# ScalarE and VectorE of an edge MLP work by unit, index lists come by DMA, and an attention sum gets four buffers of scaled rows

### What does this kernel compute?

```python
h = relu(layernorm(x))
# layer 0: an MLP on every edge, summed by target
ef = concatenate([h[src], h[dst]], axis=1)          # 206250 x 256
m = leaky_relu(layer_norm(ef @ w1 + b1, g1, be1), 0.2)
m = leaky_relu(layer_norm(m @ w2 + b2, g2, be2), 0.2)
x = x + segment_sum(m * edge_weight[:, None], dst, 6250)
...
# layer 2: attention; its last sum, by source, of weighted rows
weighted = alpha_mean[:, None] * h_proj[dst]
h_prime = segment_sum(weighted, src, 6250)
```

### Which lines change?

In the MLP:

- ScalarE no longer copies the indices. SyncE brings them with a DMA from the kept list, on one semaphore for each buffer, after the same wait for the unit two before.
- The root of the variances is taken once for a unit (8 columns) instead of once for each half (4 columns), in both layers; a half's squares now wait for the squares before them.
- The affine step of ScalarE, and on VectorE the scale of the first layer (`normal1`) and the leaky step (`leaky1`), are one instruction for a unit instead of two. Their waits are for the whole unit. TensorE's waits follow.

In the attention sum the scaled rows have R = 4 buffers instead of 2, so ScalarE may start scaling unit u when TensorE is done with unit u - 4 instead of u - 2; TensorE's loop is over four units instead of two.

```diff
--- before.py
+++ after.py
@@ -768,7 +768,7 @@
     with ExitStack() as ctx:
         m = Mem(nc, ctx, "sum_attention")
         data = m.sb("values", [P, R, S, C])
-        scaled = m.sb("values_scaled", [P, 2, S, C])
+        scaled = m.sb("values_scaled", [P, R, S, C])
         landed = [m.sem(f"landed{b}") for b in range(R)]
         scaled_ready, cleared, waited = m.sem("scaled_ready"), m.sem("cleared"), m.sem("waited")
         scatter = Scatter(nc, z, m, table, keyF, out, iota_in_psum=True, S=S)
@@ -788,10 +788,10 @@
             def _(act):
                 def scaling(u, b):
                     act.wait_ge(landed[b], (u - b) * (16 // R) + 16)
-                    if not peeled(u):
-                        act.wait_ge(scatter.unit_done, 2 * u)
+                    if not (isinstance(u, int) and u < R):
+                        act.wait_ge(scatter.unit_done, 2 * u - 2 * (R - 2))
                     for j in range(S):
-                        act.activation(scaled[:, b % 2, j, :], data[:, b, j, :], ACT.Copy,
+                        act.activation(scaled[:, b, j, :], data[:, b, j, :], ACT.Copy,
                                        scale=weightF[:, bass.ds(u * S + j, 1)]).then_inc(scaled_ready, 1)
                 in_rounds(act, scaling, NS, R)
 
@@ -810,7 +810,7 @@
                 def products(u, q):
                     scatter.tensor(pe, u * S, u * 4, lambda j: scaled[:, q, j, :],
                                    lambda j: pe.wait_ge(scaled_ready, u * S + (j + 1)))
-                in_rounds(pe, products, NS, 2)
+                in_rounds(pe, products, NS, R)
 
 
 class NodeNorm:
@@ -995,7 +995,7 @@
         m = Mem(nc, ctx, "mlp")
         ga = m.sb("ga", [P, 2, S, C])
         stage = m.sb("index_stage", [P, 2, S], I32)
-        staged, waited = m.sem("staged"), m.sem("waited")
+        staged, waited, indexed = [m.sem(f"staged{p}") for p in range(2)], m.sem("waited"), m.sem("indexed")
         y = m.sb("y", [P, 2, G, C])
         vT = m.sb("vT", [P, 2, G, P])
         zT = m.sb("zT", [P, 2, G, P])
@@ -1037,7 +1037,7 @@
                 pool.memset(z.SUM[:], 0.0).then_inc(cleared, 1)
 
                 def gathers(u, p):
-                    pool.wait_ge(staged, u + 1)
+                    pool.wait_ge(staged[p], parity_count(u, p))
                     pool.sem_inc(waited, 1)
                     for j in range(S):
                         pool.indirect_dma_start(ga[:, p, j, :], None, tabA,
@@ -1053,7 +1053,17 @@
                 sp.dma_start(rowsb[:, 0, :], g2.partition_broadcast(P)).then_inc(w_in, 16)
                 sp.dma_start(rowsb[:, 1, :], be2.partition_broadcast(P)).then_inc(w_in, 16)
                 sp.dma_start(rowsb[:, 2, :], b2.partition_broadcast(P)).then_inc(w_in, 16)
-                pairs(z, sp, lambda u, p: lookup.sync(sp, u, p, u_ready, 2), NS)
+
+                def indices(u, p):
+                    if not peeled(u):
+                        sp.wait_ge(u_ready, u * 2 - 2)
+                        sp.sem_inc(indexed, 1)
+                    sp.dma_start(stage[:, p, :], z.srcI[:, bass.ds(u * S, S)]).then_inc(staged[p], 16)
+
+                def lists(u, p):
+                    indices(u, p)
+                    lookup.sync(sp, u, p, u_ready, 2)
+                pairs(z, sp, lists, NS)
 
             @block.vector
             def _(dve):
@@ -1079,26 +1089,24 @@
                 dve.memset(ones16[:], 1.0).then_inc(w_ready, 1)
 
                 def normal1(u, p):
-                    dve.wait_ge(std1, u * 2 + 2)
+                    dve.wait_ge(std1, u + 1)
                     dve.reciprocal(rstd[:, :, 0, :], std[:, :, 0, :]).then_inc(r1, 1)
                     dve.wait_ge(r1, u + 1)
-                    for q in range(2):
-                        g = u * 2 + q
-                        if not opening(u):
-                            dve.wait_ge(t_ready, g - 1)
-                        dve.tensor_tensor(y[:, q, :, :], psU[:, q, :].rearrange("p (j f) -> p j f", j=G),
-                                          bcast(rstd[:, q, 0, :], C), ALU.mult).then_inc(y_ready, 1)
-
-                def leaky1(u, p, q):
-                    g = u * 2 + q
-                    dve.wait_ge(v_ready, g + 1)
                     if not opening(u):
-                        dve.wait_ge(h_ready, g - 1)
-                    dve.scalar_tensor_tensor(out=zT[:, q, :, :], in0=vT[:, q, :, :], scalar=SLOPE, in1=vT[:, q, :, :],
-                                             op0=ALU.mult, op1=ALU.max).then_inc(z_ready, 1)
+                        dve.wait_ge(t_ready, u * 2)
+                    dve.tensor_tensor(y[:], psU[:].rearrange("p q (j f) -> p q j f", j=G),
+                                      rstd[:, :, 0, :].unsqueeze(3).to_broadcast([P, 2, G, C]), ALU.mult
+                                      ).then_inc(y_ready, 2)
+
+                def leaky1(u, p):
+                    dve.wait_ge(v_ready, u + 1)
+                    if not opening(u):
+                        dve.wait_ge(h_ready, u * 2)
+                    dve.scalar_tensor_tensor(out=zT[:], in0=vT[:], scalar=SLOPE, in1=vT[:], op0=ALU.mult, op1=ALU.max
+                                             ).then_inc(z_ready, 2)
 
                 def normal2(u, p):
-                    dve.wait_ge(std2, u * 2 + 2)
+                    dve.wait_ge(std2, u + 1)
                     dve.reciprocal(rstd[:, :, 1, :], std[:, :, 1, :]).then_inc(r2, 1)
                     dve.wait_ge(r2, u + 1)
                     for q in range(2):
@@ -1121,27 +1129,25 @@
                 dve.wait_ge(cleared, 1)
                 scatter.start_vector(dve)
                 skewed(dve, NS, (normal1, 1), (lambda u, p: lookup.vector(dve, u, p), 0),
-                       (normal2, 2), (lambda u, p: leaky1(u, p, 0), 1), (lambda u, p: leaky1(u, p, 1), 1), (message, 2),
+                       (normal2, 2), (leaky1, 1), (message, 2),
                        (lambda u, p: scatter.vector(dve, u * S, u * 4), 3))
                 scatter.finish_vector(dve)
 
             @block.scalar
             def _(act):
-                def indices(u, p):
-                    if not peeled(u):
-                        act.wait_ge(u_ready, u * 2 - 2)
-                    act.activation(stage[:, p, :], z.srcI[:, bass.ds(u * S, S)], ACT.Copy).then_inc(staged, 1)
-
                 def root(u, q, layer, squares, var_sem, std_sem, used):
-                    g = u * 2 + q
+                    if q == 1 or not opening(u):
+                        act.wait_ge(var_sem, u * 2 + q)
                     for j in range(G):
                         ins = act.activation(junk[:, layer, j, :], squares[:, q, j, :], ACT.Square,
                                              accum_out=var[:, q, layer, j:j + 1])
                     ins.then_inc(var_sem, 1)
-                    act.wait_ge(var_sem, g + 1)
+                    if q == 0:
+                        return
+                    act.wait_ge(var_sem, u * 2 + 2)
                     if not opening(u):
                         act.wait_ge(used, u)
-                    act.activation(std[:, q, layer, :], var[:, q, layer, :], ACT.Sqrt, bias=z.eps[:], scale=1.0 / C
+                    act.activation(std[:, :, layer, :], var[:, :, layer, :], ACT.Sqrt, bias=z.eps[:], scale=1.0 / C
                                    ).then_inc(std_sem, 1)
 
                 def root1(u, p, q):
@@ -1153,13 +1159,11 @@
                     root(u, q, 1, psH, var2, std2, r2)
 
                 def affine1(u, p):
-                    for q in range(2):
-                        g = u * 2 + q
-                        act.wait_ge(t_ready, g + 1)
-                        if not opening(u):
-                            act.wait_ge(z_ready, g - 1)
-                        act.activation(vT[:, q, :, :], psT[:, q, :].rearrange("p (j e) -> p j e", j=G), ACT.Identity,
-                                       bias=cols[:, 1:2], scale=cols[:, 0:1]).then_inc(v_ready, 1)
+                    act.wait_ge(t_ready, u * 2 + 2)
+                    if not opening(u):
+                        act.wait_ge(z_ready, u * 2)
+                    act.activation(vT[:].rearrange("p q j e -> p (q j e)"), psT[:].rearrange("p q e -> p (q e)"),
+                                   ACT.Identity, bias=cols[:, 1:2], scale=cols[:, 0:1]).then_inc(v_ready, 1)
 
                 def weigh(u, p):
                     if not peeled(u):
@@ -1174,10 +1178,8 @@
                         act.sem_inc(weighted_ready, 1)
 
                 act.wait_ge(w_in, 6 * 16)
-                indices(0, 0)
-                indices(1, 1)
                 skewed(act, NS, (affine1, 1), (lambda u, p: root1(u, p, 0), 0), (lambda u, p: root2(u, p, 0), 1),
-                       (lambda u, p: root1(u, p, 1), 0), (lambda u, p: root2(u, p, 1), 1), (indices, -2), (weigh, 2))
+                       (lambda u, p: root1(u, p, 1), 0), (lambda u, p: root2(u, p, 1), 1), (weigh, 2))
 
             @block.tensor
             def _(pe):
@@ -1186,7 +1188,7 @@
```

(2 more changed lines are left out.)

### What did one profiled run look like?

How to read it: one execution, slowest core, us unless ns; L and a number is a source line. 1 busy time by engine, 2 the same in 40 slices (tenths; PEclk the granted TensorE clock), 3 DMA queues, 4 the chain that set the end, 5 groups by cost and what they waited for, 6 DMA issues and landing times. The chain is left out here.

```text
span 13164.7 us, 249756 instructions
## 1 busy us (share of the span) xinstructions
PE 7438.5 (57%) x53283; PEld 6638.2 (50%) x53485; DVE 6467.4 (49%) x18807; ACT 5700.8 (43%) x20909; POOL 8045.2 (61%) x8159
## 2 busy tenths in 40 slices
PE   5787777854444444444445985555552486444443
PEld 4666666644444444443335874444441386333343
DVE  6788787875555452222224883333334775222222
ACT  4777777753333330000004985555552375222222
POOL 4666676657777776777774006777773002777776
PEclk8999999976666666666667996777765798666666
DMA  2222222222222222222223223333338363222212
GB/s 68 59 61 60 58 61 59 60 60 77 78 77 78 76 75 58 52 52 51 52 52 62 75 72 102 104 102 103 101 103 67 93 167 97 52 52 52 52 52 57
DMA packets 911960, 950.69 MB, mean 72 GB/s; under 512 B 389311, under 2 KB 650396, under 8 KB 911772
## 3 DMA queue, kind: packets, MB, share of 16 engines
q0 software_dynamic: 260160, 534.29, 15.2%
q1 hardware_dynamic: 651740, 415.73, 13.0%
HBM read 813.62 MB, written 135.81 MB: 72 GB/s over the span
## 5 line engine op out<-in xcount | busy, mean ns | idle before, releaser
L656 POOL DMA_INDIRECT sum_sage_rows<-tabH,sum_sage_index_stage x3232 | 3059.2, 947 | 1172.0 <-issue 1005.3
L449 PE MATMUL sum_sage_acc<-sum_sage_rows,sum_sage_onehot 128*128 128x130 f32 (+1 forms) x8000 | 1725.1, 405 | 2097.6 <-DMA sum_sage_rows<-tabH,sum_sage_index_stage 2066.6
L449 PEld LDWEIGHTS sum_sage_acc<-sum_sage_rows,sum_sage_onehot 128*128 128x128 f32 x8000 | 1617.9, 310 | 2181.6 <-issue 2173.9
L1043 POOL DMA_INDIRECT mlp_ga<-tabA,mlp_index_stage x1616 | 1794.2, 1110 | 848.0 <-issue 478.5
L656 POOL DMA_INDIRECT sum_gcn_rows<-tabX,sum_gcn_index_stage x1616 | 1536.0, 951 | 1222.7 <-SPq L640 704.5
L414 DVE SCALAR_TENSOR_TENSOR sum_sage_onehot<-kept_dstF,kept_tile_base,sum_sage_iota_row 128x512 f32<-128x512 f32 x1000 | 734.7, 747 | 2488.3 <-PE sum_sage_acc L449 2436.8
L1823 POOL DMA_INDIRECT sorted_edges<-sort_record,sort_rank x1616 | 1575.4, 975 | 584.4 <-issue 486.8
L449 PE MATMUL sum_gcn_acc<-sum_gcn_rows_scaled,sum_gcn_onehot 128*128 128x128 f32 x4000 | 854.9, 403 | 1208.2 <-ACT sum_gcn_rows_scaled L678 1207.6
L449 PEld LDWEIGHTS sum_gcn_acc<-sum_gcn_rows_scaled,sum_gcn_onehot 128*128 128x128 f32 x4000 | 801.1, 307 | 1262.1 <-issue 1257.8
L414 DVE SCALAR_TENSOR_TENSOR sum_gcn_onehot<-kept_dstF,kept_tile_base,sum_gcn_iota_row 128x512 f32<-128x512 f32 x500 | 369.5, 747 | 1623.3 <-PE sum_gcn_acc L449 1621.4
L678 ACT ACTIVATE sum_gcn_rows_scaled<-sum_gcn_rows,kept_one_w 128x128 f32<-128x128 f32 x1616 | 494.1, 388 | 1500.9 <-DMA sum_gcn_rows<-tabX,sum_gcn_index_stage 1500.9
(11 more groups left out here) (409 smaller groups left out, 16763.8 us busy)
## 6 DMA issues: line engine op xcount, KB each, us to landing
sum_attention_values<-sorted_edges SPq DMA_DIRECT2D x101, 1024.0 KB
mlp_target_rows<-dst_row SPq DMA_DIRECT2D x202, 256.0 KB
sum_sage_source_rows<-src_row SPq DMA_DIRECT2D x202, 256.0 KB
sum_sage_rows<-tabH,sum_sage_index_stage POOLq DMA_INDIRECT x3232
query_sums_target_rows<-dst_row SPq DMA_DIRECT2D x202, 256.0 KB
sort_target_rows<-dst_row SPq DMA_DIRECT2D x202, 256.0 KB
sort_low_rows<-src_low_row SPq DMA_DIRECT2D x202, 256.0 KB
mlp_ga<-tabA,mlp_index_stage POOLq DMA_INDIRECT x1616
```

Source lines behind the costliest of these rows:

```text
L449: pe.matmul(self.acc[:, bank, 0:self.width], self.onehot[:, j, :], row(j), start=j == 0, stop=j == S - 1).then_inc(self.product_done, 1)
L656: pool.indirect_dma_start(data[:, q, j, 0:C], None, source, bass.IndirectOffsetOnAxis(ap=stage[:, q, j:j + 1], axis=0),).then_inc(landed[q ...
L1043: pool.indirect_dma_start(ga[:, p, j, :], None, tabA, bass.IndirectOffsetOnAxis(ap=stage[:, p, j:j + 1], axis=0),).then_inc(landed[p], 16)
```

### How fast was the old version?

| what | value |
|---|---|
| time, median of 3 | 13155.57 us (13146.71 to 13156.12) |
| profiled execution, its time | 13166.32 us |
| profiled execution, its span | 13164.7 us |
| mean granted TensorE clock | 0.741 of full speed |
| busy share PE / DVE / ACT / POOL | 57% / 49% / 43% / 61% |

### Faster or slower?

The kernel now needs 0.98% less time.

The changed kernel takes 13019.35 us (median of 3, 13015.21 to 13038.4) against 13155.57 us: a ratio of 0.9902, 95% interval 0.988 to 0.9925 (worked out over all runs, so not exactly the quotient of the two medians). The forecast was 12935 us. The time lies in the range, but the gain is 136 us where 220 us were expected.

The account below looks back on a forecast made before the run. The prediction took GpSimd's gathers to bound the MLP, with VectorE close behind. From 13156 us it took 210 us for the MLP and 10 us for the attention sum, giving about 12935 us, range 12850 to 13070 us.

Parts of the forecast that it names:

- this mechanism: MLP: ScalarE's index copy, ready early, stands behind the squares; GpSimd waits 369.5 us for it, in one case 6.43 us.
- The step on the latency of the DMA: MLP: SyncE's index DMA, issued when the buffer is free, lands after 2 to 3 us, so most long waits go.
- the size of the gain in the MLP: MLP: gathers set the pace, floor 2273 us; of GpSimd's 370 us of waiting, some 200 to 220 us gained.
- The step on the coarser handover: MLP: fewer roots and merged instructions save about 1 us a unit on ScalarE, 0.2 on VectorE; handover latency takes most back.
- The strongest way to a slower end: MLP: whole-unit handovers lengthen the ScalarE, VectorE and TensorE loop by 0.3 us a unit, giving 13215 us; chance of slower 0.07.
- The step on the attention sum: Attention sum: TensorE's 71.0 us wait looks like loading unit bounds, not lack of rows; gain 0 to 20 us.

### Why was the prediction right on the direction and too high on the gain?

Words used here: a unit is eight tiles of 128 edges, and the MLP runs over 202 of them. A step is the time from one of VectorE's first-layer reciprocals to the next, so one for each unit. Half clock is the time between 200 and 2600 us in which the clock records show TensorE at 0.5 (1.2 GHz).

**The main cause of the gain is that the index list no longer stands in ScalarE's order.** With the DMA for the lists alone, and everything else as before, the kernel took 13014.27 us against 13144.54 us, a ratio of 0.9899 (0.9883 to 0.9916); the whole change gave 0.9902 (0.988 to 0.9925). Where GpSimd had to wait, the first gather of a unit started 6.49 us (median) after its buffer was free before the change and 2.71 us after it. TensorE's wait for gathered rows fell from 136.6 to 7.4 us, and the MLP from 2679.1 to 2552.9 us. The prediction named this mechanism and forecast faster; that step was right.

**The step on the latency of the DMA was right.** It was estimated at 2 to 3 us, and from the free buffer to the first gather it measured 2.71 us (median over the 94 units whose gathers had to wait). The Trainium skill, "DMA: Bandwidth & Descriptors", section "Anatomy of one DMA — SWDGE (gpsimd) path", gives a DMA issued by GpSimd about 2 us of fixed cost; no row here splits the fixed cost of this one, which SyncE issued. The latency costs nothing here: with the lists fetched ahead of the free buffer the start came 0.83 us after it, and the kernel took 13022.41 us, the changed kernel's time.

**The step that failed is the size of the gain in the MLP.** The prediction took the gathers as what sets the pace, with a floor of 2273 us or 11.25 us a unit, and counted 200 to 220 us of GpSimd's 369.5 us of waiting for the lists as gained. That waiting fell only to 313.9 us and the stage gained 126 us: the mean step went from 13.11 to 12.48 us, not to near 11.25 us. Once the rows come in time VectorE sets the pace. The prediction had VectorE close behind at its mean of 10.2 us a unit and issue time on top, and missed that it gets its work in uneven steps. In the changed kernel 103 of 199 steps touch one node tile. They take 11.07 us at the median, and in them VectorE stands still for 1.35 us on average, of which it waits only 0.06 us for ScalarE's roots and 0.28 us for ScalarE's affine step. In 48 others VectorE makes a second pass in the sum (13.36 us), and in 48 more a second pass in the lookup (14.64 us), where it waits 2.95 us for TensorE to be done with the first. Three lines of VectorE's waits, 200 to 2600 us (engine, line, waited for: us in total, times, longest), the first of the kernel before, the others of the changed one:

```profile
DVE mlp_rstd L1083 <- ACT mlp_std L1144: 103.2, 54, 5.1
...
DVE mlp_target_onehot L346 <- PE mlp_psU L1204: 138.4, 93, 2.9
DVE mlp_rstd L1093 <- ACT mlp_std L1150: 3.2, 9, 0.6
```

Late rows reached VectorE as a wait for ScalarE's roots, and that is what went: 103.2 us before, 31.1 us with the DMA alone, 3.2 us with the whole change. What went was long steps and not the usual one: the steps with one tile fell from 11.90 to 10.98 us on average, but only from 11.28 to 11.07 us at the median. The wait for TensorE in the second lookup stayed. That the rest of GpSimd's waiting is slack was shown by fetching the lists ahead: 86 us less of it, and no change in time. Shorter steps on VectorE did change the time, by 35 us (next point).

**The step on the coarser handover was right in its net, and two runs split it.** The prediction said that fewer and larger instructions free time on ScalarE and VectorE and that whole-unit handovers give most of it back. Beside the DMA they gave back all of it: a ratio of 0.9902 for the whole change and 0.9899 without them. With VectorE's two instructions by half again and ScalarE left by unit, the kernel took 12987.21 us, a ratio of 0.9882 (0.9865 to 0.9898). So beside the DMA ScalarE's half of the merging earned 27 us (13014.27 to 12987.21 us) and VectorE's cost 35 us (13022.41 us, with the lists fetched ahead in the same job, to 12987.21 us). The loss shows on VectorE itself, 200 to 2600 us: merged, its scale and leaky step were busy for 471.2 us and it stood still for 78.0 us before them; in halves, with the DMA alone, it was 498.7 and 28.3 us. The strongest way to a slower end was that whole units lengthen the loop by 0.3 us over the pace before. That didn't come: alone, without the DMA, the work by unit was 56 us faster than the kernel before.

**Work by unit isn't only a cost, and this part stays partly open.** The roots, the affine step, the scale and the leaky step by unit, without the DMA, took 13088.59 us, a ratio of 0.9957 (0.994 to 0.9974), with TensorE still waiting 95.6 us for rows. One candidate is the clock. The three kernels with all of this merging have much less half clock in the MLP (75 to 85 us) than the kernel before and the one with the DMA alone (222 and 208 us). Two lines of the timeline, with the DMA alone:

```profile
1226.87 2.61 PE L449 MATMUL mlp_acc<-mlp_msg_weighted,mlp_onehot 128*128 128x128 f32 x16 [1.96 <-DVE mlp_onehot L414]
1229.27 1.91 PE L1194 MATMUL mlp_psT<-kept_ident,mlp_y 128*128 128x128 f32 x8
```

After 1.96 us of rest and 2.61 us of sums the next eight transposes took 1.91 us, at a granted clock of 0.50; the same eight took 1.18 us at 1214.36 us, at a granted clock of 1.00. In the kernel with the DMA alone, the 34 one-tile steps that hold some half clock take 11.63 us on average and the 69 others 10.80 us. With VectorE in halves and ScalarE by unit there are 23 such steps, and the 80 others take 10.80 us as well: in steps with one tile, what ScalarE's part earned lies in those with half clock. Rests alone don't tell where the clock falls: TensorE's matmuls rested over 1.5 us 188 times with the DMA alone and 206 times with VectorE in halves, with 208 and 140 us of half clock; in the changed kernel it was 47 times and 82 us. The other candidate, for the 56 us of the work by unit alone, is VectorE's wait for roots: 17.1 us against 103.2 us before, though it stood still for 69.3 us where it waited for the whole-unit affine step. All of this was read from the traces; no run isolates it.

**The step on the attention sum was right.** It was counted as 0 to 20 us, since TensorE's 0.7 us of idle time at each unit looked like the loading of the unit's bounds and not like a lack of rows. The stage took 645.0 us against 645.4 us, with 83.2 against 83.0 us of idle time before the products. That it isn't a lack of rows stands in the trace of the kernel before: from the second unit on, the first scaled tile was done at least 4.5 us before TensorE began, and TensorE's rest was 0.7 us. What the 0.7 us is was not shown. No run had the four buffers as its only change, but the stage's own time is the same in all six kernels profiled (645.0 to 645.8 us), three with two buffers and three with four.

### What carries over to other kernels?

When one engine's small job releases another engine's long one, ask how long after its condition is met it gets its turn in the order, and not what it costs: here a copy of 0.2 us let the gathers start 6.5 us after their buffer was free, and a DMA on SyncE, with 2.7 us of latency, was better. Before counting a wait as gain, work out the round of the next engine by its kinds of steps and not by its mean busy share; the gain ends where that round begins. Merge instructions where nobody waits for the first half: here merging paid on ScalarE (27 us) and cost on the engine that set the pace (35 us).

### What did the runs show of the hardware?

In the kernel before a single gather took 0.948 us at the median, but up to 3.1 us, and 62 of 1616 took over 2.5 us. All 62 are among the 179 that began while VectorE ran a leaky step of the first layer, which has both inputs in SBUF and is followed at once by two more such instructions. Of the 156 that began during the one-hot comparison of the sum, also with two inputs in SBUF, 105 took over 1.0 us and none over 1.47 us. Of the 297 that began during the second layer's scale, with one of its two inputs in PSUM, none took over 0.96 us. One of the 62 is the gather at 1510.41 us, which took 2.93 us while VectorE ran its leaky step and the steps behind it, with both inputs in SBUF. Two lines of its timeline:

```profile
1510.10 1.28 DVE L1097 SCALAR_TENSOR_TENSOR mlp_zT<-mlp_vT 128x512 f32<-128x512 f32 x2
...
1510.41 2.93 POOL L1043 DMA_INDIRECT mlp_ga<-tabA,mlp_index_stage  x1 [0.30 <-issue]
```

The Trainium skill, "SBUF — State Buffer", section "SBUF: two separate sides", says that whichever comes first of a VectorE instruction with two inputs in SBUF and a GpSimd operation that reads SBUF gets the port pair that they share for its whole length, and that the other blocks. The trace agrees, with 2.93 us against 0.948 us here and with the three counts above. What wasn't expected is how little it matters: with the lists fetched ahead the changed kernel has gathers of 1114 ns on average against 1053 ns and the same time, and the fastest kernel has the longest, 1126 ns.
